# Causal scores of linear attention in 64-key column tiles, with half of the head pairs holding keys and values in exchanged order

**Profiler page.** The page is one execution under the profiler, slowest core; times in us unless marked ns, Lnnn a source line. Parts: engine busy times, 40 slices in busy tenths (PEclk is TensorE's granted clock), DMA queues, the critical chain, the costliest instruction groups (busy, mean ns, idle before and its releaser), DMA issues.

```text
span 777.2 us, 34046 instructions
## 1 busy us (share of the span) xinstructions
PE 696.9 (90%) x10144; PEld 597.4 (77%) x10144; DVE 620.9 (80%) x2346; ACT 509.4 (66%) x1380; POOL 399.9 (51%) x745
## 2 busy tenths in 40 slices
PE   4998799999999999999999999999998189999993
PEld 1487688887888788878878788788886089999992
DVE  6756488888888888888888888888887658888882
ACT  1266477767777777777767776777774067777771
POOL 2223344555455445544554455445543337777795
PEclk9999799999999999999999999999999579999997
DMA  2247533433343334333433343334331345555440
GB/s 72 64 115 174 151 99 93 119 96 94 90 115 99 92 96 111 99 93 102 111 92 95 94 117 92 95 100 111 92 90 55 117 137 143 137 145 142 127 137 14
DMA packets 118838, 81.99 MB, mean 105 GB/s; under 512 B 15887, under 2 KB 113441, under 8 KB 118800
## 3 DMA queue, kind: packets, MB, share of 16 engines
q1 hardware_dynamic: 111840, 63.20, 33.0%
q0 software_dynamic: 6528, 17.72, 6.7%
q10 hardware_dynamic: 432, 0.61, 0.2%
HBM read 49.87 MB, written 32.15 MB: 106 GB/s over the span
## 4 chain that ended last, share of the span: by engine, by line
PE 49%; DVE 24%; issue 14%; DMA 4%; SPq 4%; POOL 2%; DVEq 2%; ACT 1%; POOLq 0%; ACTq 0%
DVE scoresT L644 12%; PE ring L1139 8%; PE o_ps L1005 5%; PE o_ps L1149 4%; PE ring L988 4%; PE f_ps L1149 4%; PE f_ps L1105 3%; PE f_ps L945 3%; PE o_ps L998 2%; PE m_ps L1012 2%; PE m_ps L1095 2%; SPq L266 2%; DMA parts_dram<-parts 2%; PE m_ps L1014 2%; PE m_ps L1013 2%
## 5 line engine op out<-in xcount | busy, mean ns | idle before, releaser
L439 POOL DMA_INDIRECT dispatch<-stage,slot_i x64 | 66.4, 1038 | 238.7 <-DVE std L762 169.4
L644 DVE TENSOR_TENSOR scoresT<-ring,causal 128x512 f32<-128x512 f32 x256 | 163.3, 679 | 1.8 <-PE ring L980 1.6
L980 PE MATMUL ring<-qfT,kfT 64*128 64x128 f32 x2048 | 132.8, 280 | 0.0
L980 PEld LDWEIGHTS ring<-qfT,kfT 64*128 64x128 f32 x2048 | 120.5, 189 | 10.7 <-issue 10.7
L988 PE MATMUL ring<-stack,proj_st 96*128 96x128 bf16 x1024 | 101.2, 224 | 26.7 <-DVE scoresT L644 12.0
L988 PEld LDWEIGHTS ring<-stack,proj_st 96*128 96x128 bf16 x1024 | 65.3, 100 | 58.2 <-DVE scoresT L644 45.6
L511 ACT ACTIVATE qfT<-ring 128x512 f32<-128x512 f32 x128 | 75.8, 594 | 20.9 <-PE ring L988 20.8
L518 ACT ACTIVATE kfT<-ring 128x512 f32<-128x512 f32 x128 | 76.2, 597 | 14.1 <-PE ring L988 13.3
L474 POOL DMA_INDIRECT out_x<-spare,res_i x72 | 72.1, 1002 | 22.5 <-issue 19.5
L1005 PE MATMUL o_ps<-scoresT,vaug 128*32 128x128 f32 x2048 | 80.3, 275 | 0.0
L505 ACT ACTIVATE kf<-ring 128x512 f32<-128x512 f32 x128 | 68.2, 584 | 0.0
(11 more groups left out here) (200 smaller groups left out, 1820.2 us busy)
## 6 DMA issues: line engine op xcount, KB each, us to landing
parts_dram<-parts SPq DMA_DIRECT2D x192, 64.0 KB
stack<-parts_dram SPq DMA_DIRECT2D x64, 192.0 KB, 3.0
stack<-parts_dram SPq DMA_DIRECT2D x64, 128.0 KB, 3.1
xt<-dispatch SPq DMA_DIRECT2D x36, 200.0 KB, 2.5
qfT<-dispatch SPq DMA_DIRECT2D x36, 200.0 KB, 2.5
x_in<-in_L_attn_x SPq DMA_DIRECT2D x64, 64.0 KB, 2.5
stack<-parts_dram SPq DMA_DIRECT2D x64, 64.0 KB, 3.2
w_sb<-in_L_ffn_w SPq DMA_DIRECT2D x16, 256.0 KB
```

What stands on the lines that cost most here:

```text
L439: g.indirect_dma_start(out=dispatch[:, :], out_offset=bass.IndirectOffsetOnAxis(ap=slot_i[k][:, 0:1], axis=0), in_=stage[k][:, :], in_offs ...
L644: v.tensor_tensor(scoresT[:, 4 * k:4 * k + 4, :], ring[:, (base + k) % 4, :].rearrange("p (j t) -> p j t", j=4), causal[:, None, :].to_bro ...
L980: last = mm(ring[:, (base + 2 * G + h) % 4, P * (j % 4):P * (j % 4) + P], kfT[rows, j, :], qfT[u % 2][rows, j, :], start=True, stop=True, ...
```

**Starting point.**

| what | before |
|---|---|
| median of 3 runs (lowest to highest) | 776.19 us (775.41 to 779.57) |
| time of the profiled execution | 779.04 us |
| its span in the profile | 777.2 us |
| its mean granted TensorE clock | 0.967 of full speed |
| busy: PE / PEld / DVE / ACT / POOL | 696.9 / 597.4 / 620.9 / 509.4 / 399.9 us |

**Task.**

```python
h = _layernorm(x) * (1 + ca) + sa                       # x: 8 x 1024 x 128
q, k, v = split(h @ qkv_w + qkv_b)                      # 16 heads, head_dim 8
q_prime = relu(einsum('bhld,hdm->bhlm', q, proj))       # 64 features a head
k_prime = relu(einsum('bhld,hdm->bhlm', k, proj))
context = einsum('bhlm,bhlmd->bhld', q_prime, cumsum(k_prime * v))
norm    = einsum('bhlm,bhlm->bhl',  q_prime, cumsum(k_prime))
x = x + ga * ((context / (norm + 1e-6)) @ out_w + out_b)
# then layernorm, gate, argmax, expert FFN, residual
```

**Change tried.** A score matmul (64 features by 128 keys as weights, 128 queries streamed) is split into two halves of 64 keys, each in its own quarter of TensorE's array. The keys 64 to 127 are only streamed with queries 64 to 127, since the others come before them. Key rows on the partitions take one half of the array's columns and are given to it by `tile_position`. Pairs 0 to 3 hold keys and values in natural order, pairs 4 to 7 with the two halves of the tile exchanged: for rows 64 to 127 of `qkT`, which belong to these pairs, the halves of the 128 keys change places when it is written. Each group of four pairs that is scored together holds two of either kind (`pair`); the order of the heads that this needs comes from the split loads of weights, biases and projections (`HALF`, `BLOCK`). The mask holds both orders. The value projection becomes two matmuls, the second with the halves of the tokens exchanged; for it `hT` gets a copy of its first 64 columns behind its end. The bias step of ScalarE becomes three instructions. Loads at the start are split into more pieces.

```diff
-        causal = sb("causal", [P, P])
+        causal = sb("causal", [P, 2, P])
-        hT = sb("hT", [P, P])
+        hT = sb("hT", [P, P + HALF])
...
-            load(proj_nat[:, 0, :], proj.rearrange("h d m -> (h d) m"), "proj_in")
-            load(wqkv_sb[:, :], qkv_w, "weights_in")
+            for half in range(2):
+                for G in range(2):
+                    load(proj_nat[HALF * half + BLOCK * G:HALF * half + BLOCK * G + BLOCK, 0, :],
+                         proj.rearrange("h d m -> (h d) m")[HALF * G + BLOCK * half:HALF * G + BLOCK * half + BLOCK, :], "proj_in")
+            for half in range(2):
+                for G in range(2):
+                    load(wqkv_sb[:, :, half, BLOCK * G:BLOCK * G + BLOCK],
+                         qkv_w.rearrange("p (k G c r) -> p k G c r", k=3, G=2, c=2)[:, :, G, half, :], "weights_in")
...
# ScalarE, bias of queries and keys
-                    a.activation(qkT[:, par, 0, :], m_ps[:, 0:P], ACT.Identity, bias=qb_col[:, 0:1]).then_inc(s["qk_done"], 1)
-                    a.activation(qkT[:, par, 1, :], m_ps[:, P:2 * P], ACT.Identity, bias=kb_col[:, 0:1]).then_inc(s["qk_done"], 1)
+                    a.activation(qkT[:, par, 0, :], m_ps[:, 0:P], ACT.Identity, bias=qkb_col[:, 0:1]).then_inc(s["qk_done"], 1)
+                    a.activation(qkT[0:HALF, par, 1, :], m_ps[0:HALF, P:2 * P], ACT.Identity,
+                                 bias=qkb_col[0:HALF, 1:2]).then_inc(s["qk_done"], 1)
+                    a.activation(qkT[HALF:P, par, 1, :].rearrange("p (b t) -> p b t", b=2)[:, ::-1, :],
+                                 m_ps[HALF:P, P:2 * P].rearrange("p (b t) -> p b t", b=2), ACT.Identity,
+                                 bias=qkb_col[HALF:P, 1:2]).then_inc(s["qk_done"], 1)
...
# ScalarE, hT
-                    a.activation(hT[:, :], f_ps[:, 1, 3 * P:4 * P], ACT.Identity, scale=caT_g(grp(3)),
+                    a.activation(hT[:, 0:P], f_ps[:, 1, 3 * P:4 * P], ACT.Identity, scale=caT_g(grp(3)),
+                                 bias=saT_g(grp(3))).then_inc(s["hT_done"], 1)
+                    settled(act)
+                    a.activation(hT[:, P:P + HALF], f_ps[:, 1, 3 * P:3 * P + HALF], ACT.Identity, scale=caT_g(grp(3)),
...
# VectorE, mask
-                    v.tensor_tensor(scoresT[:, 4 * k:4 * k + 4, :],
-                                    ring[:, (base + k) % 4, :].rearrange("p (j t) -> p j t", j=4),
-                                    causal[:, None, :].to_broadcast([P, 4, P]), ALU.mult).then_inc(s["s_masked"], 1)
+                    v.tensor_tensor(scoresT[:, 4 * k:4 * k + 4, :].rearrange("p (c i) t -> p c i t", c=2),
+                                    ring[:, (base + k) % 4, :].rearrange("p (c i t) -> p c i t", c=2, i=2),
+                                    causal[:, :, None, :].to_broadcast([P, 2, 2, P]), ALU.mult).then_inc(s["s_masked"], 1)
...
# TensorE, scores
+                def pair(G, k):
+                    return 4 * (k // 2) + 2 * G + k % 2
+
+                def half_scores(G, k, keys, first_query):
+                    for h in range(2):
+                        rows, j, at = slice(FEAT * h, FEAT * h + FEAT), pair(G, k), P * k
+                        last = mm(ring[keys:keys + HALF, (base + 2 * G + h) % 4, at + first_query:at + P], kfT[rows, j, keys:keys + HALF],
+                                  qfT[u % 2][rows, j, first_query:P], start=True, stop=True, tile_position=(FEAT * h, keys))
+                        if k == 3 and first_query:
+                            last.then_inc(s["s_ready"], 1)
+
                 def scores(G):
-                    for j in range(4 * G, 4 * G + 4):
-                        for h in range(2):
-                            rows = slice(FEAT * h, FEAT * h + FEAT)
-                            last = mm(ring[:, (base + 2 * G + h) % 4, P * (j % 4):P * (j % 4) + P], kfT[rows, j, :],
-                                      qfT[u % 2][rows, j, :], start=True, stop=True, tile_position=(FEAT * h, 0))
-                            if j == 4 * G + 3:
-                                last.then_inc(s["s_ready"], 1)
+                    for k in range(2):
+                        half_scores(G, k, HALF, HALF)
+                        half_scores(G, k, 0, 0)
+                        half_scores(G, k + 2, HALF, 0)
+                        half_scores(G, k + 2, 0, HALF)
...
# TensorE, projections
-                    mm(m_ps[:, 0:P], wqkv_sb[:, 0:E], hT[:, :], start=True, stop=True)
-                    mm(m_ps[:, P:2 * P], wqkv_sb[:, E:2 * E], hT[:, :], start=True, stop=True)
-                    mm(m_ps[:, 2 * P:3 * P], hT[:, :], wqkv_sb[:, 2 * E:3 * E], start=True, stop=True).then_inc(s["qkv_ready"], 1)
+                    for k in range(2):
+                        mm(m_ps[:, k * P:k * P + P], wqkv_sb[:, k, :, :].rearrange("p c r -> p (c r)"), hT[:, 0:P], start=True, stop=True)
+                    for half in range(2):
+                        last = mm(m_ps[:, 2 * P + HALF * half:2 * P + HALF * half + HALF], hT[:, HALF * half:HALF * half + P],
+                                  wqkv_sb[:, 2, half, :], start=True, stop=True)
+                    last.then_inc(s["qkv_ready"], 1)
...
# TensorE, ahead of scores(0) and of scores(1): one more semaphore instruction
+                    settled(pe)
```

More of the change, by code:

```diff
@@ L25 @@
 ROWS2 = 2 * HD
+HALF = P // 2
+BLOCK = E // 4
 SLOT_A, SLOT_W = (0, 1, 2, 0, 1, 0), (0, 0, 0, 1, 1, 2)
@@ L89, in adaln_block @@
         pad_rows = sb("pad_rows", [P, RW])
-        wqkv_sb = sb("wqkv_sb", [P, 3 * E])
-        qb_col = sb("qb_col", [P, 1])
-        kb_col = sb("kb_col", [P, 1])
+        wqkv_sb = sb("wqkv_sb", [P, 3, 2, HALF])
+        qkb_col = sb("qkb_col", [P, 2])
         vb_row = sb("vb_row", [P, E])
@@ L196, in adaln_block @@
         stored = [s[f"out{k}"] for k in range(FUNROLL)]
-        IDENT_KNOWN, HEADS_KNOWN, POOL_CONSTS = 8, 10, 19
-        N_W = 9
+        IDENT_KNOWN, HEADS_KNOWN, POOL_CONSTS = 8, 10, 21
+        N_W = 15
         N_FFN_LOADS = 4 * EXPERTS
@@ L273, in _ @@
             load_x(0)
-            load(proj_nat[:, 0, :], proj.rearrange("h d m -> (h d) m"), "proj_in")
-            load(wqkv_sb[:, :], qkv_w, "weights_in")
+            for half in range(2):
[6 more added lines that the diff above has]
+                         qkv_w.rearrange("p (k G c r) -> p k G c r", k=3, G=2, c=2)[:, :, G, half, :], "weights_in")
             load(gw_nat[:, :], gate_w, "weights_in")
-            load(vb_row[:, :], qkv_b[2 * E:3 * E][None, :].to_broadcast([P, E]), "weights_in")
+            for half in range(2):
+                load(vb_row[:, HALF * half:HALF * half + HALF].rearrange("p (G r) -> p G r", G=2),
+                     qkv_b[2 * E:3 * E].rearrange("(G c r) -> c G r", G=2, c=2)[half][None, :, :].to_broadcast([P, 2, BLOCK]), "weights_in")
             with nc.allow_non_contiguous_dma(reason="bias columns"):
-                load(qb_col[:, :], qkv_b[0:E][:, None], "weights_in")
-                load(kb_col[:, :], qkv_b[E:2 * E][:, None], "weights_in")
+                for half in range(2):
+                    for G in range(2):
+                        at = HALF * G + BLOCK * half
+                        load(qkb_col[HALF * half + BLOCK * G:HALF * half + BLOCK * G + BLOCK, :],
+                             qkv_b[0:2 * E].rearrange("(k r) -> r k", k=2)[at:at + BLOCK, :], "weights_in")
             load_x(1)
@@ L374, in _ @@
             g.memset(head_of_row[:, :], 1.0).then_inc(s["pool_consts"], 1)
-            g.memset(causal[:, :], 1.0).then_inc(s["pool_consts"], 1)
+            g.memset(causal[:, :, :], 1.0).then_inc(s["pool_consts"], 1)
             g.memset(earlier[:, :], 1.0).then_inc(s["pool_consts"], 1)
@@ L388, in _ @@
                             base=HD, pattern=[[HD, HEADS]], channel_multiplier=-1).then_inc(s["pool_consts"], 1)
-            g.affine_select(out=causal[:, :], in_=causal[:, :], compare_op=ALU.is_ge, fill=0.0, base=0,
+            g.affine_select(out=causal[:, 0, :], in_=causal[:, 0, :], compare_op=ALU.is_ge, fill=0.0, base=0,
+                            pattern=[[1, P]], channel_multiplier=-1).then_inc(s["pool_consts"], 1)
+            g.affine_select(out=causal[:, 1, :], in_=causal[:, 1, :], compare_op=ALU.is_ge, fill=0.0, base=HALF,
                             pattern=[[1, P]], channel_multiplier=-1).then_inc(s["pool_consts"], 1)
@@ L402, in _ @@
             g.iota(iota_i[:, 128:128 + TILES], pattern=[[P, TILES]], base=0, channel_multiplier=1).then_inc(s["pool_consts"], 1)
+            pool.wait_ge(s["pool_consts"], POOL_CONSTS - 1)
+            g.affine_select(out=causal[0:HALF, 1, :], in_=causal[0:HALF, 1, :], compare_op=ALU.is_ge, fill=0.0, base=-HALF,
+                            pattern=[[1, P]], channel_multiplier=-1).then_inc(s["pool_consts"], 1)
             pool.wait_ge(s["dve_setup"], SETUP_DONE)
@@ L525, in step @@
                     wait(act, s["split_r"], n + 1)
```

(31 more changed lines are left out.)

**Outcome.** Slower: a run takes 3.0% more time than it did.

The change made the kernel slower: the ratio to the kernel before is 1.030, with a 95% interval of 1.024 to 1.036. The changed kernel took 798.94 us in the profiled execution (span 796.3 us) and 800.38 us in a second run, against 775.8 us before.

A forecast was written before the change was run, and what follows sets the result against it. The prediction took a loop of PE and VectorE together to set the step's end; 776.2 us plus 5 for the split value projection and 1 for start-up loads gave 782 us, range 774 to 793.

The forecast's parts named there:

- the split of the value projection: On the loop ahead of the transposes: two matmuls instead of one add 0.02 to 0.18 us a step, 5 us in all.
- the start-up loads: At the kernel's start: nine more loads should cost about 1 us.
- the scores lie off the path: In the attention loop: the 2.06 us of scores run beside VectorE's stretch, and almost no mask waits for them.
- the longer wait: In the loop: the 0.5 us a step saved on scores turns into waiting for the third and fourth mask.
- idle time on TensorE costs nothing: In the loop: 0.5 us a step leaving PE only becomes waiting; the sum holds no charge for it.
- ScalarE's extra pieces: On ScalarE: the added instructions fall into waits that it already has, with nothing added to the sum.

**Why the prediction had the direction right and the size wrong.**

**The main cause.** The changed kernel took 1.030 times as long, about 24 us, and half of that is TensorE's clock. The smaller score tiles take 0.5 us a step (one tile of 128 tokens) off TensorE, which was waiting for VectorE's masks anyway; its wait for them grew from 9.4 to 22.5 us in 400 us of the loop. With that idle time the granted clock fell from 2.4 to 1.2 GHz five times in the loop behind 120 us, where it had not fallen before, each time at 1.8 us. Adding two matmuls to each step that compute nothing anyone reads (0.44 us) kept the clock up and brought the ratio from 1.030 to 1.015; so did making the scores whole again. The other half is the split of the value projection (ratio 1.015 to 1.007 when undone on top of the added matmuls) and the start-up loads (1.007 to 1.001 when undone as well; the last can't be told from the kernel before).

**Right: the scores lie off the path.** The prediction said so, since VectorE works without a gap from the transposes of the attention output to the last mask and TensorE waits for that. With the score tiles put alone into the kernel before, four steps at full clock took 34.4 us against 34.45 without them, while the score matmuls themselves took three quarters of their time. The Trainium skill says in TensorEngine Tiling (Array Packing), section PSUM Bottleneck: "Tiling speeds up TensorE but not PSUM evacuation". The trace agrees: two masks, which are the reads of the scores from PSUM, took 1.28 us before and after. The place of the longer wait was wrong, though: the prediction put it at the third and fourth mask, ahead of the key features, where it stayed at 0.20 us in each step. The added waits stand ahead of the query features, for the first two masks: 0.20 us in each step ahead of their second half and, in every other step, as much ahead of the first.

**Failed: that idle time on TensorE costs nothing.** This is the step that put the time out of the range of 774 to 793 us; with the clock kept up by the added matmuls the kernel took 788.07 us, inside it. The prediction took the 0.5 us as a mere longer wait, without a price. Read from the run with the added matmuls, the price was about 11 us in all (799.7 us, the mean of the two runs of the changed kernel, against 788.07). The profile before held a warning: the mean granted clock was 1.00 in the loop behind 100 us, where TensorE waited 0.2 us a step, and 0.89 from 40 to 100 us, where steps of up to 14.6 us waited for DMA (up to 5.7 us at once). In stretches of the kernel before (us, busy PE, PEld, DVE, ACT, POOL, granted clock, DMA share, GB/s):

```profile
40.00:100.00 60.00, 50.11 (x745) 42.89 (x745) 34.72 (x120) 34.58 (x91) 19.79 (x41) 0.89 0.57 146
100.00:500.00 400.00, 382.37 (x6483) 322.46 (x6482) 344.19 (x1317) 291.74 (x793) 206.94 (x419) 1.00 0.39 101
```

The Trainium skill has the rule in Perfetto Trace Analysis, section Matmul Optimizations: "The matmul engine dynamically scales power based on utilization, so it's important that matmuls execute back-to-back in batches." This case agrees in direction: five falls with the longer waits, none with the added work. With the value projection whole, waits as long went with four falls and then with none in 440 us, so what decides when the clock falls stays open.

**Mis-sized: the split of the value projection.** The prediction gave it 0.02 to 0.18 us a step, and took 0.08 (the middle is 0.10), 5 us in all. The two matmuls, of 64 streamed columns each, hold TensorE for 0.39 us, the single one of 128 columns did for 0.22. In the step it counts 0.12 us against the kernel before and 0.16 us against the same kernel with the projection whole. Made whole on top of the added matmuls it gave 6 to 8 us (788.07 to 780.5 us, ratio 1.015 to 1.007), 1 us of it at the start. The term was at the upper end, and that the range held it is partly luck: its upper end was read from the length of four bf16 matmuls (0.40 us), behind which the next one starts after 0.23 us. Half the streamed columns saved little: each of the four instructions holds TensorE for about 0.10 us where each of the two did for 0.11, and each has a weight load of the same 192 ns as before. That the weight loads set the pace is the likely reason; no run tested it by itself.

**Mis-sized: the start.** The prediction allowed 1 us for nine more loads. The first score matmul started 4.7 us later, 44.73 for 40.03 us. Loads were priced at one short issue each, but they stand in one queue ahead of others that something waits for: the last constant was issued at 12.06 in place of 6.69 us. Loads made whole again gave back 2.3 us, the value projection made whole 1.0 us. The rest, 1.4 us, was not undone. Most of it is TensorE's wait for the layernorm output ahead of three start-up projections, 0.3 us longer each with all loads whole (1.03, 0.95 and 0.48 us for 0.74, 0.66 and 0.18), where ScalarE's second copy of that output stands in the chain with up to 0.41 us. The prediction had ScalarE's extra pieces fall into waits that it already has; by this chain, this one did not at the start.

**Right: ScalarE's extra pieces in the loop.** 39 us more busy time on ScalarE (548.6 for 509.4) cost nothing in a step: with all of it in place and the value projection whole, four steps took 34.3 us, not more than the 34.45 us before.

**What to carry to other kernels.**

Before taking work off a nearly full TensorE, see in the waits whether it already stands for another engine. Here the work saved was then worth nothing on the path, and less than nothing once the longer waits let the granted clock fall. A change that shrinks one stage should be summed with all that it needs elsewhere: here a split matmul ahead of the binding engine and more loads in a queue at the start cost as much as the clock. A quick test for the clock is a matmul that nothing reads, put where TensorE waits: if that makes the kernel faster and the falls are gone from the profile, idle time is the cause.

**What the runs showed of the hardware.**

Short waits were enough in sum to let the clock fall to 1.2 GHz: in the changed kernel none of TensorE's waits from 120 to 580 us was longer than 0.3 us, and the clock fell five times there. Over the eight kernels profiled, TensorE's waits for masks in these 460 us part them in two. Five with 10.8 to 12.9 us (the kernel before, the scores whole, and the three with added matmuls) have no fall; three with 22.4 to 26.4 us (the changed kernel, the one with the value projection whole, the tiles alone) have five, four and seven.

When the falls come differs. In the changed kernel they are eight steps apart, each about 72 us behind the last; with the value projection whole there were four in a row early and then none in 440 us.

The four quarters of the array worked at once without visible loss: 64 instructions of 64 by 64 took 1.50 us where 32 of 64 by 128 took 1.99 us, the ratio of the columns streamed.
